# The last group of a graph layer: multiplied with x times the weights, or with x and the weights at the end

## The edit

The last group gets an hT of its own: x is the weights and adj moves, as in the other groups, and its own rows of x are added the same way. Its degrees come from TensorE: after the products of a chunk, adj is loaded as weights once more and multiplied with a column of ones. After the last chunk VectorE copies hT, takes the degree, and TensorE makes the product with the weights. xw, the turning of x, both copies on ScalarE and the constants for them are gone.

```diff
-LAST_STEPS = ("DEG", "Z", "NORM_SQ", "EPS_DEG", "M", "Y", "EPS_M", "STATS", "MOMENTS", "INV_STD", "OUT")
+LAST_STEPS = ("HT", "DEG", "Z", "NORM_SQ", "EPS_DEG", "M", "Y", "EPS_M", "STATS", "MOMENTS", "INV_STD", "OUT")
...
-            for part in range(X_PARTS):
-                copy_xw(part)
...
             def take_degree(g):
                 if g == LAST:
                     dve.wait_ge(chunk_multiplied, GROUP_END[LAST])
-                    nc.vector.tensor_scalar(deg[:, cols(g)], last_ps[:, D:D + 1], 1.0, None,
+                    nc.vector.tensor_copy(hT[g][:, :], hT_ps[g][:, 0:P]).then_inc(tail_step, 1)
+                    nc.vector.tensor_scalar(deg[:, cols(g)], last_deg_ps[:, 0:1], 1.0, 1.0, ALU.add,
                                             ALU.max).then_inc(tail_step, 1)
...
                 after(g, "DEG")
-                if g < LAST:
-                    dve.wait_ge(zn_made, g + 1)
+                dve.wait_ge(zn_made, g + 1)
...
+                if g == LAST:
+                    last = count_last(c)
                 last.then_inc(chunk_multiplied, 1)

-            def multiply_last(c):
+            def count_last(c):
                 for s in range(c.steps):
                     j = c.first + s
                     for nodes in HALVES:
                         at = s * c.cols + nodes.start
-                        last = nc.tensor.matmul(last_ps[nodes, 0:D + 1], ring[:, c.slot, at:at + P // 2], xw[:, j, :],
-                                                start=False, stop=(j == NB - 1), skip_group_check=True)
-                last.then_inc(chunk_multiplied, 1)
...
+                        last = nc.tensor.matmul(last_deg_ps[nodes, 0:1], ring[:, c.slot, at:at + P // 2], ones[:, :],
+                                                start=(j == 0), stop=(j == NB - 1), skip_group_check=True)
+                return last
...
             def neighbour_part(g):
-                pe.wait_ge(hT_copied, g + 1)
+                if g == LAST:
+                    pe.wait_ge(tail_step, step(LAST, "HT"))
+                else:
+                    pe.wait_ge(hT_copied, g + 1)
...
-                if g < LAST and c.number == ADD_OWN_AT:
+                if c.number == ADD_OWN_AT:
                     add_own(g)
...
-                if c.index in TURN_AT:
-                    turn_x(TURN_AT.index(c.index))
-                if c.index in PRODUCT_AT:
-                    make_xw(PRODUCT_AT.index(c.index))
-                if c.index == START_LAST_AT:
-                    start_last()
...
-                if c.group < LAST:
-                    multiply(c)
-                else:
-                    multiply_last(c)
+                multiply(c)
                 between(c)
+            neighbour_part(LAST)
```

More of the change, by code:

```diff
@@ L22 @@
 BASE = [sum(GROUPS[:g]) for g in range(len(GROUPS))]
-X_PARTS = 8
-PART = NB // X_PARTS
 SLOTS = 28
@@ L33 @@
 TRANSPOSE_OWN_AT, SELF_PART_AT = 5, 6
-TURN_AT = (8, 11, 15, 18, 22, 25, 29, 32)
-PRODUCT_AT = (10, 13, 17, 20, 24, 27, 31, 34)
-START_LAST_AT = 45
 NEIGHBOURS_AT = (None, 3, 1)
@@ L41 @@
 assert sum(GROUPS) == OWN and all(sum(s) == NB for s in STEPS) and max(GROUPS) * P <= BANK
-assert GROUPS[LAST] == 1 and SLOTS % SUM_CHUNKS == 0 and PART * D <= BANK and OWN <= PART
+assert GROUPS[LAST] == 1 and SLOTS % SUM_CHUNKS == 0
 F32 = mybir.dt.float32
@@ L102, in gnn_resnorm @@
         w_self_b = params_sb[0:D + 1, D:2 * D]
-        w_neigh_pair = sb("w_neigh_pair", [P, 2 * D])
         sums = [sb(f"sums{g}", [P, SUM_STEPS * n * P]) for g, n in enumerate(GROUPS[:LAST])]
-        x_pairs = sb("x_pairs", [P, PART // 2, P])
-        xw = sb("xw", [P, NB, D + 1])
         xT = sb("xT", [D + 1, OWN, P])
-        hT = [sb(f"hT{g}", [P, n * P]) for g, n in enumerate(GROUPS[:LAST])]
+        hT = [sb(f"hT{g}", [P, n * P]) for g, n in enumerate(GROUPS)]
         z_self = sb("z_self", [P, OWN, D])
@@ L126, in gnn_resnorm @@
         out_sb = sb("out_sb", [P, OWN, D])
-        hT_ps = [ps(f"hT_ps{g}", [P, BANK]) for g in range(LAST)]
+        hT_ps = [ps(f"hT_ps{g}", [P, BANK]) for g in range(LAST + 1)]
         z_self_ps = ps("z_self_ps", [P, OWN, D])
@@ L133, in gnn_resnorm @@
         deg_ps = ps("deg_ps", [P, BANK])
-        last_ps = ps("last_ps", [P, BANK])
-        x_pairs_ps = last_ps
-        xw_ps = z_self_ps
+        last_deg_ps = ps("last_deg_ps", [P, BANK])
         xT_ps = [hT_ps[1][0:D, :], zn_ps[1][0:D, :]]
@@ L141, in gnn_resnorm @@
         params_landed = sem("params_landed")
-        pair_made = sem("pair_made")
         consts_set = sem("consts_set")
@@ L147, in gnn_resnorm @@
         chunk_summed = sem("chunk_summed")
[L148 to L151, removed]
         xT_made = sem("xT_made")
@@ L166, in gnn_resnorm @@
         out_stored = sem("out_stored")
-        CONSTS = 5
+        CONSTS = 3
         OUTS = 2
@@ L177, in zn @@
         def zn(g, k):
-            if g == LAST:
-                return last_ps[:, 0:D]
-            return zn_ps[g][:, (k - BASE[g]) * D:(k - BASE[g] + 1) * D]
+            return zn_ps[g % LAST][:, (k - BASE[g]) * D:(k - BASE[g] + 1) * D]
         block = ctx.enter_context(nc.Block())
@@ L206, in _ @@
             pool.memset(ones[:, :], 1.0).then_inc(consts_set, 1)
-            pool.memset(xw[:, :, D:D + 1], 1.0).then_inc(consts_set, 1)
-            pool.memset(w_neigh_pair[:, :], 0.0).then_inc(consts_set, 1)
             pool.wait_ge(consts_set, CONSTS - 1)
@@ L216, in _ @@
             act.dma_start(params_sb[:, :], params).then_inc(params_landed, 16)
[L218 to L221, removed]
             act.wait_ge(xT_made, 1)
@@ L230, in _ @@
             nc.scalar.activation(z_self[:, :, :], z_self_ps[:, :, :], ACT.Copy).then_inc(z_self_copied, 1)
[L232 to L241, removed]
             def copy_hT(g):
```

## What the kernel has to compute

```python
deg = clip(sum(adj, axis=1, keepdims=True) + 1.0, 1.0, None)
h_neigh = (adj @ x + x) / deg
z = concatenate([x, h_neigh], axis=1) @ W + b
out = relu(z)
out = out / maximum(norm(out, axis=1, keepdims=True), 1e-12)
result = layernorm(x + out, axis=-1)      # eps 1e-5
```

## Baseline

| what | us |
|---|---|
| median of 3 runs | 126.45 |
| time of the profiled execution | 125.92 |
| its span on the slowest core | 124.3 |
| TensorE matmuls busy | 92.1 |
| TensorE weight loads busy | 48.3 |
| VectorE busy | 73.2 |
| ScalarE busy | 21.9 |
| queue that carries adj and x, share of the 16 DMA engines | 89.3% |

### Its profile

How to read it: one execution, slowest core, us unless ns; L and a number is a source line. 1 busy time by engine, 2 the same in 40 slices (tenths; PEclk the granted TensorE clock), 3 DMA queues, 4 the chain that set the end, 5 groups by cost and what they waited for, 6 DMA issues and landing times.

```text
span 124.3 us, 2181 instructions; the slowest of 8 cores (121.7 to 124.3 us)
## 1 busy us (share of the span) xinstructions
PE 92.1 (74%) x744; PEld 48.3 (39%) x744; DVE 73.2 (59%) x89; ACT 21.9 (18%) x59; POOL 1.0 (1%) x9
## 2 busy tenths in 40 slices
PE   0000497789999999999999989984964585896820
PEld 0000121655465444446545457721220121785810
DVE  2000033777777777777569557899895475843241
ACT  0000500031111223111112330500240000103510
POOL 3000000000000000000000000000000000000000
PEclk9999999999999999999999999999999999999999
DMA  2998999999999999999999999999999999997120
GB/s 74 239 283 272 322 328 351 315 335 357 348 319 336 349 340 339 356 260 290 286 314 311 296 345 336 286 314 338 358 323 309 324 325 324 320 302 252 57 79 11
DMA packets 12394, 36.12 MB, mean 291 GB/s; under 512 B 1504, under 2 KB 2272, under 8 KB 12256
## 3 DMA queue, kind: packets, MB, share of 16 engines
q1 hardware_dynamic: 12096, 35.69, 89.3%
q10 hardware_dynamic: 288, 0.30, 1.2%
HBM read 35.72 MB, written 0.26 MB: 290 GB/s over the span
## 4 chain that ended last, share of the span: by engine, by line
SPq 41%; PE 25%; DMA 24%; issue 6%; DVE 2%; ACT 1%; DVEq 0%; ACTq 0%
SPq L196 39%; DMA ring<-adj 24%; PE hT_ps L429 12%; PE last_ps L458 4%; PE last_ps L440 3%; PE z_self_ps L474 3%; PE z_self_ps L501 2%; ACT xT L227 1%; PE hT_ps L490 1%; PE hT_ps L483 1%; PE zn_ps L490 1%; SPq L194 1%; SPq L193 1%; SPq L189 0%; DVE out_sb L400 0%
## 5 line engine op out<-in xcount | busy, mean ns | idle before, releaser
L429 PE MATMUL hT_ps<-ring,x_sb 128*64 128x512 f32 (+1 forms) x256 | 59.9, 569 | 23.7 <-DMA ring<-adj 23.0
L306 DVE TENSOR_TENSOR sums<-sums,ring 128x2048 f32<-128x2048 f32 (+1 forms) x28 | 56.7, 2025 | 22.0 <-DMA ring<-adj 21.6
L429 PEld LDWEIGHTS hT_ps<-ring,x_sb 128*64 128x64 f32 x256 | 17.1, 138 | 50.6 <-issue 48.1
L300 DVE TENSOR_TENSOR sums<-ring 128x1024 f32<-128x1024 f32 (+1 forms) x4 | 4.4, 1090 | 16.1 <-DMA ring<-adj 16.1
L440 PE MATMUL last_ps<-xw,ring 128*64 128x65 f32 x256 | 9.8, 223 | 1.7 <-DMA ring<-adj 1.2
L458 PEld LDWEIGHTS last_ps<-identity,x_sb 128*128 128x128 f32 x64 | 7.7, 191 | 6.3 <-issue 6.3
L474 PEld LDWEIGHTS z_self_ps<-w_neigh_pair,x_pairs 128*128 128x128 f32 x64 | 7.7, 191 | 6.3 <-issue 6.3
L440 PEld LDWEIGHTS last_ps<-xw,ring 128*64 128x64 f32 x256 | 8.8, 137 | 2.8 <-issue 2.3
L474 PE MATMUL z_self_ps<-w_neigh_pair,x_pairs 128*128 128x128 f32 x64 | 9.3, 288 | 0.0
L458 PE MATMUL last_ps<-identity,x_sb 128*128 128x128 f32 x64 | 9.3, 288 | 0.0
L240 ACT ACTIVATE xw<-z_self_ps 128x512 f32<-128x512 f32 x8 | 4.8, 597 | 18.1 <-PE z_self_ps L474 18.1
(11 more groups left out here) (42 smaller groups left out, 27.5 us busy)
## 6 DMA issues: line engine op xcount, KB each, us to landing
ring<-adj SPq DMA_DIRECT2D x32, 512.0 KB, 19.0
ring<-adj SPq DMA_DIRECT2D x32, 384.0 KB, 16.7
ring<-adj SPq DMA_DIRECT2D x14, 256.0 KB, 11.6
x_sb<-x SPq DMA_DIRECT2D x1, 2048.0 KB, 11.0
ring<-adj SPq DMA_DIRECT2D x4, 128.0 KB, 13.2
out<-out_sb ACTq DMA_DIRECT2D x1, 224.0 KB, 2.9
params_sb<-params ACTq DMA_DIRECT2D x1, 64.0 KB, 11.1
out<-out_sb SPq DMA_DIRECT2D x1, 32.0 KB, 1.5
```

The source lines that it names most:

```text
L300: nc.vector.tensor_tensor(part[:, to * half:(to + 1) * half], src[:, 0, :], src[:, 1, :], ALU.add).then_inc(chunk_summed, n)
L306: nc.vector.tensor_tensor(to, to, src, ALU.add).then_inc(chunk_summed, n)
L429: last = nc.tensor.matmul(hT_ps[g][half * D:(half + 1) * D, 0:c.cols], x_sb[:, j, :], ring[:, c.slot, s * c.cols:(s + 1) * c.cols], start= ...
```

## Expected

Bound by the adjacency stream up to about 105 us, then by TensorE's last group: TensorE ending 4.3 to 6.7 us later plus 0.6 us of tail, together 5 to 7, taken as 5.6 from 126.45, gives 132.0 us, range 129.0 to 134.2.

## Measured

The edit cost 9.3% of the run time.

The kernel after the change took 136.96 us (median of 4 runs, 136.41 to 137.91), the kernel before 125.8 us in the same comparison: 1.0929 times, with an interval of 1.0793 to 1.1065. The change costs 11 us. The profiled execution took 137.48 us, its slowest core 135.9 us.

What follows compares the result with a forecast made beforehand.

Steps and rivals of the forecast that it cites:

- What is removed lies off the path: Up to about 105 us the kernel waits for the adjacency stream; removing 64 turning and 64 weight instructions gains nothing.
- A step costs 0.24 to 0.28 us, TensorE ends 4.3 to 6.7 us later: Last group on TensorE: count 0.13 to 0.17 us plus products 0.12 us a step, 64 steps, ending at 123 to 125.4 us.
- The tail grows by 0.6 us: After TensorE's last group, copying hT, the weight product and two hand-overs add an estimated 0.6 us.
- The rows' prices hold in the last group: Last group on TensorE: instructions cost as in the profile before, 0.033 to 0.042 us for count, 0.058 for shared 128-column products.
- The strongest way to end not slower: Last group: products hidden, 12.7 us plus 1.07, TensorE ends at 120.2, kernel about 128.5 us; within 2% had chance 0.12.

## Looking back

### Why the prediction was wrong

The main cause: in the last group the change gives TensorE a count of 256 instructions that move one column each, and under them the granted clock falls from 1.00 to 0.50 while TensorE is the engine that sets the end. A chunk of four steps (eight instructions of the product with x, sixteen of the count) then takes 1.71 us instead of 0.90. In the profiled execution four of eight cores fell, the slowest at 108 us; it needed 25.2 us from its first chunk of four steps to the last instruction, where a core that kept its clock needed 15.3. With the count widened to 64 columns of ones, and nothing else changed, no core of the profiled execution fell in the last group, and the kernel took 131.29 instead of 136.96 us. So of the 11 us some 5.7 are the clock (136.96 - 131.29), and some 5 the count at full clock (131.29 against 126.28 us with the count left out).

Point by point:

- *What is removed lies off the path.* Right. With x times the weights gone and the count left out, the kernel took 1.0008 times the time of before (0.9966 to 1.0051). TensorE was busy 14.10 of 20 us from 40 to 60 us instead of all 20, and the stream stayed at a DMA share of 1.01.
- *A step costs 0.24 to 0.28 us, TensorE ends 4.3 to 6.7 us later.* Right in kind and a little too dear. At full clock a step took 0.225 us (0.90 us for four). A core that kept its clock needed 16.4 us from the first count (103.19 us) to its last instruction (119.57), where the last group before took 12.35 us from 106.38 to 118.73, so 4.0 us more. With the count widened to 64 columns TensorE ended at 122.61 us on the slowest core, 3.9 us after the 118.73 of before. The forecast had no term for a pause of TensorE in the middle of a chunk, 0.25 to 2.17 us by core after the change, though the rows of before show one of 0.39 us before 116.41 us.
- *The tail grows by 0.6 us.* Right. With the widened count it was 4.35 us from TensorE's last product of the group to the issue of the last store (122.61 to 126.96 us), against 3.73 before (118.73 to 122.46): 0.62 us more. The last store before:

```profile
122.46 0.35 SPq L199 DMA_DIRECT2D out<-out_sb  x1
```

- *The rows' prices hold in the last group.* This is the step that failed. Every price came from rows at a granted clock of 1.00, and the forecast took it for given, without a reason, that the clock stays there; in its place the runs showed 0.50 on the slowest core and 1.71 us a chunk, worth some 5.7 us of the end. It even said that the instructions are paid per instruction and not per column, which is so: 64 columns took the same 0.90 us a chunk as one. But the clock did not stay where it was with one column, and did with 64. The kernel with the widened count came at 131.29 us, near the forecast 132.0, and that is in part luck: its slowest core took 17.2 us from the first count to the last (105.39 to 122.61), within the 16.6 to 19 us of the forecast, but 1.58 us of them were the pause, which made up for the cheaper steps.
- *The strongest way to end not slower: the products hide under the loads, all at 0.033 us.* It didn't come: six instructions a step in 0.225 us are 0.038 us each at full clock, and the end came 11 us later.

That the clock had to do with work missing earlier was tested and fell: with x times the weights made again, unused, four cores still went to 0.50 and the kernel took 136.39 us. And the narrow column needs nothing else of the change: the kernel before, with one column moved in its last group instead of 65, fell to 0.50 in all eight cores and took 1.0203 times its time (1.0095 to 1.0311) with less to do.

The Trainium skill, "TensorE: Matmul & The Clock Gate", section on the HAM clock gate, says that half rate is the default and that activity releases it. The two levels are the ones seen here, 1.00 and 0.50; but the clock stayed at 0.50 through stretches in which the profile shows TensorE busy 5.00 of 5.00 us. The same page, in the section "Wait — 56ns, not 53.3ns?", puts the least distance from one matmul's start to the next at about 25 ns; the sixteen instructions of the count took 0.90 - 0.46 = 0.44 us at full clock, 28 ns each, which agrees.

What stays open: why four cores fell and four did not. In the profiled execution after the change the pause in the last group was 0.84 to 2.17 us on the four that fell and 0.25 to 0.80 us on the four that held, and each of the four fell after its pause, 0.4 to 2.3 us later. With x times the weights made again it was the same: 0.96 to 1.60 us on the four that fell, 0.38 to 0.93 on the four that held. So the pause may decide which cores fall; that was not tested by itself. It is not enough without the narrow column: with 64 columns, pauses of up to 1.90 us brought no fall. Nor is a narrow column the only thing after which the clock falls: after the change cores 3 and 4 were at 0.50 between 94 and 102 us, under products with 384 columns and waits for data, were back at 1.00 before the last group, and held there.

### What to carry to other kernels

A price read from rows holds at the clock of those rows: when a change alters what TensorE does in a stretch that sets the end, ask whether the granted clock will hold there, and look at all the cores, since the slowest one sets the time and a few are enough. A product with one moving column was no cheaper here than one with 64 (both took 0.90 us a chunk at full clock), and it came out dearer, since the clock fell under it. Taking away work that lies off the path gained nothing here (126.28 against 125.95 us); what is put in its place should not land in the stretch where the data has run out and one engine alone carries the end.

### What the runs showed of the hardware that was not expected

- Under a stream of matmuls with one moving column the granted clock fell to 0.50 and stayed there, although the profile shows TensorE busy 5.00 of 5.00 us; with 64 or 65 columns it held 1.00 in the last group. In the profiled executions the fall came to four of eight cores where such instructions alternate with 128-column products, and to all eight where they stood nearly alone.
- TensorE pauses once in the middle of a chunk of the last group, where no wait for data stands in the program: 0.25 to 2.17 us by core after the change. The kernel before has it on six cores, 0.39 to 0.94 us. The profile puts it down to issue and no releaser; its cause was not looked for.
- After the change the clock also dipped to 0.50 somewhere between 28 and 36 us on all eight cores, before on two (on core 6 it was at 0.50 from 30 to 33 us), and on four cores once more between 51 and 102 us. With x times the weights made again three of eight did (one execution each). With such dips on six of eight cores, the kernel without the count took the time of before (126.28 against 125.95 us), while the stream ran at its full share (1.01 in 40 to 60 us after the change).
